# A mixture of experts on one core: two token tiles in the partition halves, the first matrix in 64-row tiles, the second in four 64x64 tiles

### Which function is being tuned?

```python
rh = relu(f @ router_w1 + router_b1)                      # 64 -> 32
p = softmax(rh @ router_w2 + router_b2)                   # 6 experts
top_w, top_i = top_k(p, 2)
g = softmax(top_w)
h1 = relu(einsum('bsd,edh->bseh', f, expert_w1) + expert_b1)
h2 = relu(einsum('bseh,ehf->bsef', h1, expert_w2) + expert_b2)
eo = einsum('bsef,efo->bseo', h2, expert_w3) + expert_b3
out = h + sum over the chosen two of g * eo
```

### What was edited?

Two neighbouring token tiles now lie in the two partition halves of the transposed tokens (`u2t` is 128 partitions x 2304 columns instead of 64 x 4608), so that 128 columns stand for 256 tokens. The work is cut into five chunks (four of 512 columns, one of 256) times three pairs of experts: 15 units. In a unit, the first matrix is applied as two tiles of 64 rows x 128 columns, one per partition half, each into its own bank; for the second half its two experts are swapped. The second matrix is applied as four 64x64 tiles. ScalarE evicts all first products, and the second products of the first five units; VectorE evicts the second products of the other ten. The third product is unchanged in itself, but all nine groups of it, and the turning of the gates, now come behind the last unit; the gates' rows are evicted by ScalarE instead of VectorE. The router's first product works on both halves as well.

Constants and the evictions of the logits are laid out to match. The core of the diff:

```diff
+CHUNKS = [(512 * c, 512 if c < 4 else 256) for c in range(5)]
+MOE_UNITS = [(c, k) for c in range(5) for k in range(EP)]
+NU = len(MOE_UNITS)
+UA = 5
...
-        u2t = ab1[0:64, 0:B * L]
-        gtt = ab1[64:70, 0:B * L]
+        u2t = ab1[:, 0:B * L // 2]
+
+        def gtt(n):
+
+            return ab1[64:70, 2304 + 512 * n:2304 + 512 * (n + 1)] if n < 6 else sp1[64:70, 1024 + 512 * n:1024 + 512 * (n + 1)]
+
         wr1 = sp1
...
-        NM = EP * TILES // 4
-        ha = hb1[:, 0:512 * NM]
-        hr = [hb1[:, 512 * (NM + i):512 * (NM + i + 1)] for i in range(4)]
+        hr = [hb1[:, 13824 + 512 * i:13824 + 512 * (i + 1)] for i in range(4)]
+
+        def hidden(c, k, h):
+
+            at = 512 * (2 * (EP * c + k) + h) if c < 4 else 512 * 2 * EP * 4 + 256 * (2 * k + h)
+            return hb1[:, at:at + CHUNKS[c][1]]
...
+            for u in range(UA, NU):
+                ch, k = MOE_UNITS[u]
+                for h in range(2):
+                    dve.wait_ge(e2_mm, 2 * u + h + 1)
+                    V.tensor_scalar(hidden(ch, k, h), banks[2 + 4 * (u % 2) + h][:, 0:CHUNKS[ch][1]], c("eb2", lo=k, n=1), 0.0,
+                                    ALU.add, ALU.max).then_inc(e2_dve, 1)
             dve.wait_ge(gate, 3)
-            for g in range(9):
-                dve.wait_ge(gt_mm, g + 1)
-                V.tensor_copy(gtt[:, 512 * g:512 * (g + 1)], banks[7 - g % 2][0:E, :]).then_inc(gt_out, 1)
...
-            for g in range(9):
-                act.wait_ge(tp2_mm, g + 1)
-                A(u2t[:, 512 * g:512 * (g + 1)], banks[5 + g % 3][0:64, :], ACT.Copy).then_inc(tp2_out, 1)
-            for g in range(3):
-                rows = slice(0, P if g < 2 else 32)
-                act.wait_ge(rh_mm, g + 1)
-                A(rh[g][rows, :], banks[g][rows, :], ACT.Relu, bias=c("rb1", rows)).then_inc(rh_act, 1)
-            for m in range(NM + 1):
-                if m < NM:
-                    act.wait_ge(e1_mm, m + 1)
-                    if m >= 4:
-                        act.wait_ge(e2_mm, m - 3)
-                    A(hr[m % 4], banks[m % 2][:, :], ACT.Relu, bias=c("eb1", lo=m % EP, n=1)).then_inc(e1_act, 1)
-                if m:
-                    act.wait_ge(e2_mm, m)
-                    A(ha[:, 512 * (m - 1):512 * m], banks[2 + (m - 1) % 2][:, :], ACT.Relu,
-                      bias=c("eb2", lo=(m - 1) % EP, n=1)).then_inc(e2_act, 1)
-                if m == 1:
+            for ch, (at, n) in enumerate(CHUNKS):
+                act.wait_ge(tp2_mm, ch + 1)
+                A(u2t[:, at:at + n], banks[5 + ch % 3][:, 0:n], ACT.Copy).then_inc(tp2_out, 1)
+            for h in range(2):
+                act.wait_ge(rh_mm, 1)
+                A(rh[h], banks[h][:, :], ACT.Relu, bias=c("rb1")).then_inc(rh_act, 1)
+            for h in range(2):
+                act.wait_ge(rh_mm, 2)
+                A(rh[2][0:32, 256 * h:256 * h + 256], banks[2 + h][0:32, 0:256], ACT.Relu, bias=c("rb1", slice(0, 32))
+                  ).then_inc(rh_act, 1)
+
+            def relu1(u):
+                ch, k = MOE_UNITS[u]
+                n = CHUNKS[ch][1]
+                for h in range(2):
+                    act.wait_ge(e1_mm, 2 * u + h + 1)
+                    if u >= 2:
+                        act.wait_ge(e2_mm, 2 * (u - 2) + h + 1)
+                    A(hr[2 * (u % 2) + h][:, 0:n], banks[4 * (u % 2) + h][:, 0:n], ACT.Relu, bias=c("eb1", lo=EP * h + k, n=1)
+                      ).then_inc(e1_act, 1)
+
+            def relu2(u):
+                ch, k = MOE_UNITS[u]
+                for h in range(2):
+                    act.wait_ge(e2_mm, 2 * u + h + 1)
+                    A(hidden(ch, k, h), banks[2 + 4 * (u % 2) + h][:, 0:CHUNKS[ch][1]], ACT.Relu, bias=c("eb2", lo=k, n=1)
+                      ).then_inc(e2_act, 1)
+
+            relu1(0)
+            relu1(1)
+            for u in range(NU):
+                if u < UA:
+                    relu2(u)
+                if u + 2 < NU:
+                    relu1(u + 2)
+                if u == 0:
                     act.wait_ge(gate, 1)
                     A(pr, lg, ACT.Exp).then_inc(gate_act, 1)
-                if m == 9:
+                if u == UA - 2:
                     act.wait_ge(gate, 2)
                     A(gs[:, 7], gs[:, 6], ACT.Exp).then_inc(gate_act, 1)
+            for g in range(9):
+                act.wait_ge(gt_mm, g + 1)
+                A(gtt(g), banks[g % 4][0:E, :], ACT.Copy).then_inc(gt_out, 1)
...
-            for g in range(9):
-                if g in (0, 4):
-                    pe.wait_ge(ln_dve, 6 if g == 0 else 8)
-                if g >= 3:
-                    pe.wait_ge(tp2_out, g - 2)
+            for ch, (at, n) in enumerate(CHUNKS):
+                if ch in (0, 2):
+                    pe.wait_ge(ln_dve, 6 if ch == 0 else 8)
+                if ch >= 3:
+                    pe.wait_ge(tp2_out, ch - 2)
+                for k in range(n // P):
+                    t = 8 * ch + 2 * k
+                    ins = tr(banks[5 + ch % 3][:, P * k:P * (k + 1)], un[:, t:t + 2, :].rearrange("p t d -> p (t d)"), c("ident"))
+                ins.then_inc(tp2_mm, 1)
+            pe.wait_ge(tp2_out, 5)
+
+
+            for ch, (at, n) in enumerate(CHUNKS):
+                for h in range(2):
+                    rows = slice(64 * h, 64 * h + 64)
+                    ins = mm(banks[h if ch < 4 else 2 + h][32 * (ch % 4):32 * (ch % 4) + 32, 0:n], c("rw1", rows),
+                             u2t[rows, at:at + n], start=True, stop=True)
+                if ch >= 3:
+                    ins.then_inc(rh_mm, 1)
+            for h in range(2):
+                pe.wait_ge(rh_act, h + 1)
                 for k in range(4):
-                    ins = tr(banks[5 + g % 3][0:64, P * k:P * (k + 1)], un[:, 4 * g + k, :], c("ident"))
-                ins.then_inc(tp2_mm, 1)
-            pe.wait_ge(tp2_out, 9)
-
-            def cols(n):
-                return u2t[:, 512 * n:512 * (n + 1)]
-
-
-            for g in range(3):
-                for q in range(4 if g < 2 else 1):
-                    ins = mm(banks[g][32 * q:32 * q + 32, :], c("rw1", slice(0, 64)), cols(4 * g + q), start=True, stop=True)
-                ins.then_inc(rh_mm, 1)
-            for g in range(3):
-                rows, w = slice(0, P if g < 2 else 32), 24 if g < 2 else E
-                pe.wait_ge(rh_act, g + 1)
+                    ins = mm(banks[4][:, 96 * h + 24 * k:96 * h + 24 * (k + 1)], rh[h][:, P * k:P * (k + 1)], c("rw2"),
+                             start=True, stop=True)
+                ins.then_inc(lg_mm, 1)
+            pe.wait_ge(rh_act, 4)
+            for h in range(2):
+                for k in range(2):
+                    at = 192 + E * (2 * h + k)
+                    ins = mm(banks[4][:, at:at + E], rh[2][0:32, 256 * h + P * k:256 * h + P * (k + 1)],
+                             c("rw2", slice(0, 32), n=E), start=True, stop=True)
+            ins.then_inc(lg_mm, 1)
+
+            def first(u):
+                ch, k = MOE_UNITS[u]
+                at, n = CHUNKS[ch]
+                if u == 1:
+                    pe.wait_ge(gate, 1)
+                if u >= 2:
+                    pe.wait_ge(e1_act, 2 * (u - 1))
+                for h in range(2):
+                    rows = slice(64 * h, 64 * h + 64)
+                    mm(banks[4 * (u % 2) + h][:, 0:n], c("ew1", rows, lo=P * k, n=P), u2t[rows, at:at + n],
+                       start=True, stop=True).then_inc(e1_mm, 1)
+
+            def second(u):
+                ch, k = MOE_UNITS[u]
+                n = CHUNKS[ch][1]
+                pe.wait_ge(e1_act, 2 * u + 2)
+                if u >= 2:
+                    pe.wait_ge(e2_act, 2 * min(u - 1, UA))
+                if u >= UA + 2:
+                    pe.wait_ge(e2_dve, 2 * (u - 1 - UA))
+                for h in range(2):
+                    for i in range(2):
+                        rows, o = slice(64 * i, 64 * i + 64), i if h == 0 else 1 - i
+                        ins = mm(banks[2 + 4 * (u % 2) + h][64 * o:64 * o + 64, 0:n], c("ew2", rows, lo=64 * (EP * h + k), n=64),
+                                 hr[2 * (u % 2) + h][rows, 0:n], start=True, stop=True)
+                    ins.then_inc(e2_mm, 1)
+
+            def gates_to_rows(g):
+                if g >= 4:
+                    pe.wait_ge(gt_out, g - 3)
                 for k in range(4):
-                    ins = mm(banks[4][:, 96 * g + w * k:96 * g + w * (k + 1)], rh[g][rows, P * k:P * (k + 1)],
-                             c("rw2", rows, n=w), start=True, stop=True)
-                ins.then_inc(lg_mm, 1)
-
-            def gates_to_rows():
-                pe.wait_ge(gate, 3)
-                for g in range(9):
-                    if g >= 2:
-                        pe.wait_ge(gt_out, g - 1)
-                    for k in range(4):
-                        ins = tr(banks[7 - g % 2][0:E, P * k:P * (k + 1)], gates[:, 4 * g + k, 1:E + 1], c("ident"))
```

(71 more changed lines are left out.)

### What does the profiler show before the change?

The page is one execution under the profiler, slowest core; times in us unless marked ns, Lnnn a source line. Parts: engine busy times, 40 slices in busy tenths (PEclk is TensorE's granted clock), DMA queues, the critical chain, the costliest instruction groups (busy, mean ns, idle before and its releaser), DMA issues.

```text
span 1315.5 us, 27203 instructions
## 1 busy us (share of the span) xinstructions
PE 1130.7 (86%) x10486; PEld 668.1 (51%) x10486; DVE 761.7 (58%) x1151; ACT 676.8 (51%) x891; POOL 173.6 (13%) x164
## 2 busy tenths in 40 slices
PE   7999988796979896789896779898799968989996
PEld 3554577453568553568553558544223223832464
DVE  2001858487758667668667668758654426440365
ACT  2222346576856587766687765677862230043221
POOL 1000012122012112002212002212320000000021
PEclk9777989998889899798899798899799978565798
DMA  2000848430357640247640246710000000000000
GB/s 70 25 10 1 235 159 276 123 127 0 88 152 237 174 144 0 70 144 257 179 144 0 66 138 225 207 31 14 20 1 0 2 2 1 0 0 0 0 17 21
DMA packets 45095, 110.55 MB, mean 84 GB/s; under 512 B 9928, under 2 KB 9928, under 8 KB 44808
## 3 DMA queue, kind: packets, MB, share of 16 engines
q1 hardware_dynamic: 35296, 90.74, 21.4%
q10 hardware_dynamic: 9216, 16.78, 5.4%
q0 software_dynamic: 448, 1.19, 0.2%
HBM read 73.83 MB, written 1.18 MB: 57 GB/s over the span
## 4 chain that ended last, share of the span: by engine, by line
PE 55%; issue 20%; DVE 12%; ACT 5%; POOL 4%; DMA 2%; DVEq 1%; POOLq 0%; ACTq 0%; SPq 0%
PE bank L1121 7%; PE bank L1106 5%; PE bank L1073 4%; PE bank L1148 3%; PE bank L1382 3%; PE bank L1388 3%; PE bank L1281 3%; PE bank L1009 3%; DVE eb L521 3%; PE bank L998 2%; PE bank L1373 2%; PE bank L1083 2%; PE bank L1325 2%; PE bank L1256 2%; PE bank L1027 2%
## 5 line engine op out<-in xcount | busy, mean ns | idle before, releaser
L1190 PE MATMUL bank<-cst,abuf 128*128 128x256 f32 x512 | 132.1, 401 | 18.6 <-ACT hbuf L904 10.5
L1121 PE MATMUL bank<-big 128*64 128x16 f32 x4096 | 135.9, 213 | 8.6 <-issue 8.6
L1121 PEld LDWEIGHTS bank<-big 128*64 128x64 f32 x4096 | 132.6, 143 | 18.8 <-issue 18.8
L568 DVE BATCH_NORM_STATS2 stats<-hbuf 128x6 f32<-128x512 f32 x128 | 85.1, 688 | 87.5 <-ACT hbuf L904 84.4
L1190 PEld LDWEIGHTS bank<-cst,abuf 128*128 128x128 f32 x512 | 93.1, 193 | 83.8 <-issue 47.0
L509 DVE TENSOR_SCALAR rb<-xd,tv 128x512 f32<-128x512 f32 x128 | 107.7, 882 | 17.1 <-DVE xd L503 12.8
L832 ACT ACTIVATE eb<-xd,tv 128x512 f32<-128x512 f32 x128 | 85.2, 714 | 52.6 <-POOL basis L373 44.1
L367 POOL TENSOR_TENSOR basis<-eb 128x512 f32<-128x512 f32 x32 | 41.3, 1292 | 491.7 <-DVE eb L521 441.3
L1106 PE MATMUL bank<-cst,abuf 128*64 128x64 f32 x2048 | 81.9, 252 | 16.0 <-DMA abuf<-stage 15.1
L843 ACT ACTIVATE rb<-rb 128x1024 f32<-128x1024 f32 x64 | 67.6, 1057 | 44.6 <-DVE rb L514 33.1
L521 DVE SCALAR_TENSOR_TENSOR eb<-eb,tv,rb 128x512 f32<-128x512 f32 x128 | 89.7, 743 | 0.0
(11 more groups left out here) (262 smaller groups left out, 1742.7 us busy)
## 6 DMA issues: line engine op xcount, KB each, us to landing
big<-wspec SPq DMA_DIRECT2D x128, 512.0 KB, 5.6
abuf<-stage SPq DMA_DIRECT2D x64, 256.0 KB, 3.5
abuf<-big ACTq DMA_DIRECT2D x64, 256.0 KB, 4.3
abuf<-toks SPq DMA_DIRECT2D x8, 256.0 KB, 3.8
abuf<-ctail SPq DMA_DIRECT2D x1, 1035.0 KB, 4.7
posb<-pos SPq DMA_DIRECT2D x4, 256.0 KB, 3.2
posb<-pos POOLq DMA_DIRECT2D x4, 256.0 KB, 7.8
out<-tok SPq DMA_DIRECT2D x8, 128.0 KB, 2.0
```

What stands on the lines that cost most here:

```text
L568: V.bn_stats(stats[:, q, :], hbuf[:, q % BP, 512 * (q // BP):512 * (q // BP + 1)]).then_inc(o_stats, 1)
L1121: ins = mm(banks[p % 2][64 * i:64 * i + 64, :].rearrange("p (b k r) -> p k b r", b=B, r=2)[:, kx], wring[:, n % NW, 512 * i + C * k:512 * ...
L1190: ins = mm(banks[OB[(2 * pair + hh) % NO]][:, 256 * h:256 * (h + 1)], abuf[:, 2 * xg + h, P * (2 * jj + hh):P * (2 * jj + hh + 1)], c("idf ...
```

### How fast was the old version?

| what | value |
|---|---|
| median of 3 runs | 1325.76 us (1314.66 to 1330.42) |
| profiled execution, its own time | 1317.18 us |
| its span in the trace | 1315.5 us |
| TensorE busy (matmul) | 1130.7 us, 86% |
| VectorE busy | 761.7 us, 58% |
| ScalarE busy | 676.8 us, 51% |
| GpSimd busy | 173.6 us, 13% |
| mean granted TensorE clock | 0.86 |

### Faster or slower?

Change in run time: -3.8%.

| what | before | after |
|---|---|---|
| median | 1323.45 us (with one run more than above) | 1273.52 us (1270.76 to 1274.71, 4 runs) |
| ratio | | 0.9623, 95% interval 0.9561 to 0.9685 |
| profiled execution, its own time / its span | 1317.18 / 1315.5 us | 1273.85 / 1272.2 us |
| mean granted TensorE clock | 0.860 | 0.871 |

The changed kernel is about 50 us faster. Up to the last layer norm both kernels do the same work, but the trace of before had it done at 1156.0 us and that of after at 1162.5 us, so the spans differ by less than the medians.

What follows compares the result with a forecast made beforehand. The experts stage was taken as bound by TensorE, the later outputs by VectorE. About 136 us become 42 + 3 + 46 - 3 = 88, saving 48 us off 1325.76: 1278 us, range 1262 to 1300.

Steps and rivals of the forecast that it cites:

- The rivals: Follow-up forecasts' alternatives for the expert products: waits, instruction count or second-matrix packing raise the clock, or passes alone gain; no chances given.
- Two tiles of the first matrix, and four of the second, share one pass: Expert products: tiles run side by side, so 27 pairs become 13.5 slots of two passes, 54 us at half clock.
- The clock decides: Expert units: 38 us estimated at full clock, 54 us of products at half clock; mostly the high level expected, 42 us.
- What the clock is worth: Low clock throughout: experts take 57 us and outputs about 9 us more, ending near 1303 us.
- What the packing is worth: Expert products: packing makes 27 pairs 13.5 slots, 54 us at half clock, units about 38 us at full clock.
- The outputs no longer overlap: Outputs after the experts: VectorE sets the pace, 5.1 us a group, 46 us for nine; gates to rows adds 3 us.
- Transposes and router save 3 us: Ahead of the experts: packed transposes and router save about 3 us.

### Why was the prediction right, and where it was not?

The main cause of the 50 us is that the products of the first matrix no longer leave half of the array's rows unused, and that TensorE's granted clock then rose. With the first product merely made on all 128 rows, the upper weights zero, and nothing packed, the kernel took 1288.6 us beside 1322.0: 33 of the 50 us. In the trace, the stage from the last layer norm to the end went from 152.8 us to 116.7, and the changed kernel has 103.0.

Not all of these 36 us are the clock. Ahead of the turning of the gates, 31 products took 61.8 us before, 2.00 us each, and 29.2 us on 128 rows, with their start and one wait in it. At 1.05 us each, the price at the high level in the kernel before, they would have saved about 27 us; so I put 27 us down to the clock and the other 9 to products that take 0.86 us once they no longer alternate with 64-row ones (estimates from these rows).

The clock and the packing save the same time twice, so what each is worth depends on which is taken first. With the first product on 64 rows and the clock low, packing the second matrix alone took the products from 107.5 us to 75.3, 32 us less; with the first product on 128 rows and the clock high, from 49.2 us to 41.9, 7 us less. In the changed kernel, a pair of 64-row tiles took 2.01 us at the low level, and four 64x64 tiles, in the run with the first product on 64 rows, 1.91 us. So with both packed the units would take 13.5 x 3.92 = 53 us at the low level (an estimate) beside 38.1 us measured, so as the last step the clock is worth 15 us, not 27.

Before, TensorE alternated products of 64 rows and of 128 rows, without a gap, at a granted clock of 0.50 (1.2 GHz) for 60 us; with the outputs moved behind all products it did so for 104 us on end. With the halves packed, or the same products on 128 rows, the clock went to 1.00 (2.4 GHz) within some 6 us. The rivals fell one by one. It is not the packing of the second matrix, the number of passes or the count of instructions: with the second matrix packed, but the first on 64 rows one after the other, the kernel took 1310.5 us at 0.50; with that first product on 128 rows, as many passes and all else alike but the layout of the tokens and the router, 1274.1 us at 1.00. Nor is it the alternation of tile sizes, as 64-row pairs in turn with 128x128 products stayed at 1.00 (1279.9 us). The Trainium skill ("TensorE: Matmul & The Clock Gate", Part 1) says that the low level is the default and that sustained matmul activity releases it. Here the trace agrees only in part: 104 us of back-to-back products, every other one on half of the rows, did not release it.

The prediction, point by point:

- **Two tiles of the first matrix, and four of the second, share one pass (one stream of 512 columns through the array), so that 27 pairs of products become 13.5.** Right. A pair of 64-row tiles took 1.06 us and four 64x64 tiles 1.02 us at the high level, each as long as one product. The estimate of 1.21 us from the 64x64 products of an earlier stage was a little high. The Trainium skill ("TensorEngine Tiling (Array Packing)", Overview) gives up to 2x for a dimension of 64 at most. These rows come near it: two products of 128 rows, one behind the other, took 1.91 us in the run with the first matrix unpacked.
- **"The clock decides", mostly high, 42 us for the units.** Right in direction and nearly in size: 38.1 us measured, with two stretches at the low level, the first 6 us and some 3 us after TensorE had waited from 1192.6 to 1195.6 us. There ScalarE's queue held the second exponential (L1022), which waits for VectorE's ranking (L770), in front of evictions that TensorE needed (L1000). The waits of the kernel after, from 1180 to 1200 us (who for whom: us in total, times, longest):

```profile
PE bank L1426 <- ACT hbuf L1000: 4.6, 4, 3.0
...
ACT big L1022 <- DVE big L770: 2.7, 1, 2.7
```

- **What the clock is worth: 1303 us if it stayed low, so 25 us.** Mis-sized. Of the 25 us, 15 lay in the expert products, and that agrees with the estimate above (53 us beside 38.1). The other 9 or so were outputs slowed by the low level, and those would not have come: in both runs whose products stayed at 0.50 throughout, the outputs behind them ran almost wholly at 1.00, 44.2 us with nothing packed and 46.2 us with the second matrix packed. By these rows the low clock would have ended near 1289 us (an estimate), not 1303.
- **What the packing is worth.** The forecast counted the clock on top of a packed kernel and had no price for the clock without packing. Measured, the rows alone bring 36 us of the stage, and packing and the rest of the change add 14: 11 in the products and 5 in the turning of the gates, less 2 elsewhere. Put back alone, the second matrix unpacked costs 5 us (108.2 us of stage) and the first, on 128 rows, 4 us in the units and 2 us of stage (105.4): with only one of them packed, the waits for ScalarE take up part of the difference.
- **The outputs no longer overlap, 46 us and 3 for the gates.** The times came out, 45.6 us, and 1.9 us for turning the first gates after a wait of about 1 us, but the reason was wrong, and that is luck. The pace was said to be VectorE's, and it was TensorE's: in the outputs TensorE was busy 40.0 of 40 us and VectorE 33.9; a group takes TensorE 4.9 us, and 5.2 with four turned gate tiles between, while VectorE needs 4 x 0.62 + 1.92 + 0.43 = 4.83. Two near-equal bounds had hidden the error. It was also no loss: with the clock high and nothing packed, the kernel took the same with the outputs behind or in between (1287.3 and 1288.6 us). At the low clock the same move cost 21.7 us. The chain of the kernel after goes through TensorE alone, 1.22 us for each of the four token tiles of a group (L1445 the three expert pairs, L1449 the gates' row):

```profile
1244.35 0.86 PE bank L1445 x6
1245.21 0.36 PE bank L1449 x2
1245.57 0.86 PE bank L1445 x6
1246.44 0.36 PE bank L1449 x2
```

- **Transposes and router save 3 us.** Missed: from the layer norm to the first expert product 10.4 us became 11.1. The transposes with their copies shortened from 4.8 to 2.9 us, but the logits' small products took 5.4 us in place of 2.9, since this part ran at 0.50 throughout, where before it had run mostly at 1.00. The windows show the clock, of the kernel before and of the kernel after, and the chains the times:

```profile
1156.00:1166.00 10.00, 9.25 (x60) 6.30 (x60) 0.00 (x0) 5.28 (x9) 0.00 (x0) 0.82 0.01 2
...
1162.00:1173.00 11.00, 9.92 (x52) 7.29 (x52) 0.46 (x1) 3.43 (x7) 0.00 (x0) 0.50 0.01 1
```

```profile
1156.05 3.63 PE bank L1336 x16
...
1160.83 2.76 PE bank L1346 x18
1163.59 2.88 PE bank L1352 x24
```

```profile
1165.45 2.77 PE bank L1385 x20
1168.25 3.61 PE bank L1392 x16
1171.86 1.80 PE bank L1399 x8
```

The first chain is the kernel before (transposes, router, logits), the second the kernel after (router, then the logits in two parts). Both have 24 instructions for the logits, which take 0.12 us each at the high level and 0.22 at the low one.

The sum came out near (48 us saved foretold, 49.8 us of the stage measured; 1278 us foretold, 1273.5 measured) in part by luck: transposes and router missed by 3.7 us, and the units, at 38.1 us instead of 42, missed by 3.9 us the other way.

What stays open is what exactly the clock follows. The run on 128 rows streamed real tokens through rows with zero weights; a stream of zeros through those rows was not tried, so rows in use and changing data are not told apart. Nor was the low level with both matrices packed ever seen for long, so the 53 us above stay an estimate; only the second matrix's packing was measured at both levels.

### What carries over to other kernels?

When TensorE is busy without a gap and its products still take twice their time, look at the granted clock and at how many rows the products use before counting passes; a product on 64 rows may be cheaper as one on 128 rows with zero weights, which here gave two thirds of the gain for a few changed lines. Test a packing against that cheap variant, and say at which clock: the packing of the second matrix alone was worth 32 us of products at the low level and 7 at the high one. And a change of order must be judged at the clock that it will run at: the same move cost 21.7 us at the low level and nothing at the high one.

### What did the runs show of the hardware?

- A dense stream of products of 512 columns can stay at 0.50 for 104 us on end. It did so with 64 and 128 rows in turn, and for 70 us with two 64-row products to one group of four 64x64 tiles.
- Where 64-row and 128-row products alternated, each took 2.00 us at the low level and 1.05 us at the high one; where all were 128x128, 0.86 us at the high one. Two alike behind one another, between others of another tile, took 3.71 us at the low level (64 rows) and 1.91 us at the high one (128 rows).
- TensorE waited 3.05 us for ScalarE, and after that the clock fell for about 3 us, although the work had resumed. Three groups of products took 4.8 us there, which take 3.1 us at the high level: the wait cost 1.7 us more in slow products.
- The part before this stage ended anywhere from 1156 to 1174 us in the eight traces, with the same instructions, so stages are better compared from a common mark than by spans.
